# Another order of the work behind the linear attention, and the first softmax norms taken into its last turn

### What is the reference?

```python
x = x + _L0_attn_a_ref(_layernorm(x, axis=-1), wq, wk, wv, wo)       # linear attention, H=16, DH=128
x = x + _L0_ffn_ref(_layernorm(x, axis=-1), router_w, ..., out_b)    # 8 experts, top 2, gelu
x = x + _L0_attn_b_ref(_layernorm(x, axis=-1), Wq, bq, ..., bo)      # softmax attention, H=16, D=16
x = x + _L0_ffn_ref(_layernorm(x, axis=-1), router_w, ..., out_b)

# in _L0_attn_b_ref
q = _rope(proj(Wq, bq)); k = _rope(proj(Wk, bk)); v = proj(Wv, bv)
att = jnp.einsum('bhqd,bhkd->bhqk', q, k) / scale
att = jax.nn.softmax(jnp.where(causal, att, -jnp.inf), axis=-1)
y = jnp.einsum('bhqk,bhkd->bhqd', att, v)
```

### Which lines change?

The order of all slots behind the linear attention, and most of their banks, are new. It was laid by a search in which the durations of the instructions were altered at random by 5 per cent. Before, `score_max` and `score_exp` used the bank pairs at 0, 2 and 4; now they use those at 0 and 2 alone, and the banks 4, 5 and 6 are for the other slots. The experts of chunks 8 to 10 and the norms of chunk 11 of the second layer now stand among the exponentials; before, that was the case for chunk 8 and part of chunk 9.

The norms of softmax chunks 0 and 1, the turn of chunk 0 and its copy leave the text and stand in the last turn of the linear loop, on all four engines (`LB` is the softmax norm). The memset of `v_all` becomes a slot of its own, and the waits for the pads are split accordingly. The maxima of one unit are placed by 2 DMAs of two rows, not by 4 DMAs of one row.

```diff
-        ALL_AUX = 16 * 2 * HALVES
+        ALL_AUX = 16 * 2
 ...
         order_text = """
-            soft_stats0 casts0 base7 soft_moments0 soft_stats1 soft_rsqrt0 stats7 moments7 rsqrt7 soft_normalize0
-            soft_moments1 soft_turn0@0 soft_stats2 soft_rsqrt1 normalize7 soft_copy0 turn_norm7@1 qk0@0 pads0
...
-            score_exp53@0 exponent53 read_max69 score_exp54@0 exponent54 score_exp55@4 moments10 score_exp56@2 rsqrt10
...
-            expert61@2 gelu58 name15 mix57 expert62@6 mix58 gelu59 mix59 expert63@0 bias60 shares15 turn_mixed14@5
+            stats7 moments7 rsqrt7 qk0@1 v0@0 soft_turn1@6 soft_copy1 soft_stats2 soft_moments2 qk_bias0 soft_rsqrt2
+            normalize7 v1@2 cos0 turn_norm7@5 soft_normalize2 soft_turn2@4 qk1@6 copy_norm7 pads0 soft_stats3
...
+            score_max78@0 copy_max14 score_exp57@2 expert40@6 exponent57 score_exp58@2 mix37 read_max78
...
+            residual12 project13@2 bias63 base13 mix_two15 residual13 gelu62 mix61 base14 copy_mixed14 mix62
+            project14@4 gelu63 mix63 residual14 turn_mixed15@3 copy_mixed15 project15@3 base15 residual15
         """
@@ place_maxima @@
                 for h in range(2):
-                    for half in range(HALVES):
-                        row = h * P // 2 + AUX + half
-                        src = 32 * (u % 2) + (h * HALVES + half) * TILES
-                        sp.dma_start(qT_all[row:row + 1, pair, f * W:(f + 1) * W].bitcast(F32),
-                                     maxT[src:src + TILES, :]).then_inc(aux_ready[u], 16)
+                    row = h * P // 2 + AUX
+                    src = 32 * (u % 2) + h * HALVES * TILES
+                    sp.dma_start(qT_all[row:row + HALVES, pair, f * W:(f + 1) * W].bitcast(F32),
+                                 maxT[src:src + HALVES * TILES, :]).then_inc(aux_ready[u], 16)
@@ GpSimd, step1 @@
+                if is_known(lin, LAST):
+                    deviation(0, LB)
                 if lin is not None:
                     add_queries(lin, 3)
+                if is_known(lin, LAST):
+                    deviation(1, LB)
@@ GpSimd, behind the loop @@
+            def set_values():
+
+                pool.memset(v_all[:], 1.0).then_inc(v_set, 1)
+
             def pads():
-                pool.wait_ge(lin_res, NC)
                 pool.memset(q_stack[:, :, STACK - 1, :].bitcast(F32), 0.0).then_inc(pads_ready, 1)
                 pool.memset(k_stack[:, :, STACK - 1, :].bitcast(F32), 0.0).then_inc(pads_ready, 1)
-                pool.memset(v_all[:], 1.0).then_inc(pads_ready, 1)
                 pool.memset(max_halves[:].bitcast(F32), 0.0).then_inc(pads_ready, 1)
@@ ScalarE, step1 @@
+                if is_known(lin, LAST):
+                    scale_and_shift(0, 0, LB, 0)
                 if moe is not None:
                     mix_two(moe)
                     gelu(moe, 2)
+                if is_known(lin, LAST):
+                    copy_norm(0, LB, bank[LIN["xT"]])
@@
                 if lin is not None:
                     copy_queries(lin, 3)
                     copy_outputs(lin, 2)
+                if is_known(lin, LAST):
+                    scale_and_shift(1, 1, LB, 0)
@@ TensorE, lin_project @@
                     take("y", n)
+                    if is_known(n, LAST):
+                        pe.wait_ge(LB.s_xnT, 1)
@@ TensorE, step1 @@
                 if norm is not None:
                     lin_norm(norm)
+                if is_known(lin, LAST):
+                    transpose_norm(0, LB, take("xT", LAST))
@@ VectorE, step1 @@
+                if is_known(lin, LAST):
+                    soft_stats(0)
+                    moments(0, LB)
                 if lin is not None:
                     weigh(lin, 1)
                     turn_q(lin, 3)
@@
+                if is_known(lin, LAST):
+                    soft_stats(1)
+                    wait(dve, LB.s_shift, 1)
+                    moments(1, LB)
```

More of the change, by code:

```diff
@@ L290, in hybrid_block @@
[L290 to L294, removed]
@@ new lines, in hybrid_block @@
+            qk_bias1 pads1 soft_rsqrt3 choose7 low0 low1 qk2@4 v2@1 cos1 soft_normalize3 stack0@0 sin1 v_bias1
+            locate7 expert29@6 keep0 bias28 rot_add1 stack1@2 gelu28 casts0 v_bias2 name7 bias29 soft_stats4 shares7
+            soft_turn3@3 stack2@5 stack3@1 keep1 high2 expert30@0 high3 qk_bias2 soft_moments4 low2 low3 stack4@4
+            gelu29 soft_copy3 keep2 stack5@6 cos2 mix_two7 keep3 sin2 soft_stats5 bias30 mix29 stack6@2 qk3@3 keep4
+            rot_add2 keep5 keep6 stack7@4 soft_rsqrt4 high4 qk_bias3 expert31@5 high5 low4 low5 sin3 stack8@1 cos3
@@ new lines, in hybrid_block @@
+            stack9@6 bias31 soft_normalize4 gelu30 keep7 mix30 rot_add3 soft_turn4@0 v3@3 stack10@4 v_bias3 keep8
+            gelu31 soft_moments5 mix31 stack11@5 score_max0@2 soft_rsqrt5 base7 soft_copy4 keep9 high6 qk4@0
+            read_max0 low6 high7 keep10 low7 soft_stats6 stack12@1 soft_normalize5 keep11 qk_bias4 stack13@6 keep12
+            stack14@5 keep13 soft_moments6 sin4 cos4 stack15@0 keep14 score_max1@2 keep15 turn_mixed7@6 soft_turn5@4
+            read_max1 soft_rsqrt6 rot_add4 score_max2@0 read_max2 score_max3@2 read_max3 score_max4@0 copy_mixed7
@@ new lines, in hybrid_block @@
+            high8 v4@5 soft_copy5 soft_normalize6 read_max4 score_max5@2 low8 score_max6@0 v_bias4 read_max5 qk5@4
+            read_max6 score_max7@2 stage0 qk_bias5 score_max8@0 turn_max0@5 read_max7 stack16@4 project7@6 read_max8
+            copy_max0 keep16 high9 score_max9@2 score_max10@0 residual7 stage1 stack17@4 read_max9 v5@5 keep17
+            read_max10 soft_turn6@6 turn_max1@4 score_exp0@2 low9 sin5 soft_copy6 copy_max1 score_max11@0 exponent0
+            qk6@6 read_max11 cos5 soft_stats7 score_max12@0 stage2 soft_moments7 v_bias5 score_exp1@2 rot_add5
@@ new lines, in hybrid_block @@
+            soft_rsqrt7 clear0 read_max12 qk_bias6 exponent1 v6@4 stack18@5 clear1 score_exp2@2 score_max13@0 high10
+            keep18 stack19@6 exponent2 read_max13 turn_max2@5 stage3 v_bias6 weigh0 soft_normalize7 copy_max2 keep19
+            clear2 low10 score_exp3@2 score_max14@0 high11 exponent3 stack20@4 stack21@6 soft_turn7@5 read_max14
+            soft_copy7 low11 sin6 clear3 cos6 score_max15@2 score_exp4@0 qk7@5 read_max15 exponent4 keep20
+            turn_max3@4 rot_add6 soft_base0 copy_max3 keep21 score_exp5@2 score_max16@0 exponent5 stack22@4 stage4
@@ new lines, in hybrid_block @@
+            read_max16 clear4 weigh1 qk_bias7 clear5 keep22 high12 score_exp6@2 score_max17@0 exponent6 low12
+            stack23@5 read_max17 weigh2 clear6 score_exp7@2 high13 keep23 stack24@4 low13 exponent7 score_max18@0
+            keep24 weigh3 clear7 score_exp8@2 exponent8 clear8 cos7 read_max18 stack25@6 turn_max4@5 score_max19@0
+            keep25 stage5 read_max19 sin7 rot_add7 score_exp9@2 sums0 exponent9 stack26@4 v7@6 clear9 keep26
+            score_max20@2 score_max21@0 copy_max4 high14 read_max20 weigh4 v_bias7 read_max21 score_exp10@2 outs0@4
@@ new lines, in hybrid_block @@
+            stack27@5 turn_max5@6 exponent10 low14 stage6 score_exp11@0 copy_max5 clear10 score_max22@2 keep27
+            exponent11 turn_max6@6 read_max22 weigh5 clear11 copy_max6 high15 score_exp12@0 score_max23@2 exponent12
+            stack28@5 low15 read_max23 stack29@6 keep28 clear12 score_exp13@0 weigh6 exponent13 score_max24@2 stage7
+            divide0 weigh7 read_max24 clear13 score_exp14@0 sums1 stack30@4 exponent14 stack31@5 keep29
+            score_exp15@2 clear14 score_max25@0 exponent15 weigh8 read_max25 keep30 clear15 score_exp16@2 keep31
@@ new lines, in hybrid_block @@
+            score_max26@0 exponent16 weigh9 read_max26 clear16 score_max27@2 turn_max7@6 read_max27 score_max28@0
+            copy_max7 read_max28 score_exp17@2 weigh10 exponent17 score_exp18@0 clear17 score_max29@2 exponent18
+            outs1@6 read_max29 weigh11 clear18 score_exp19@0 divide1 score_max30@2 sums2 exponent19 read_max30
+            clear19 score_max31@0 read_max31 score_exp20@2 weigh12 exponent20 stage8 score_exp21@0 clear20
+            score_max32@2 exponent21 read_max32 clear21 score_exp22@0 exponent22 score_max33@2 read_max33 clear22
@@ new lines, in hybrid_block @@
+            score_max34@0 read_max34 score_max35@2 outs2@5 read_max35 score_max36@0 read_max36 score_max37@2
+            read_max37 score_exp23@0 turn_max8@4 exponent23 weigh13 divide2 copy_max8 clear23 score_max38@0 stage9
+            weigh14 read_max38 weigh15 score_max39@2 sums3 turn_max9@6 read_max39 outs3@5 score_exp24@0 divide3
+            copy_max9 exponent24 score_max40@2 read_max40 turn_out0@4 turn_out1@6 copy_out0 score_max41@0 read_max41
+            score_max42@2 out0@4 read_max42 score_max43@0 copy_out1 soft_residual0 score_exp25@2 read_max43 out1@6
@@ new lines, in hybrid_block @@
+            soft_base1 exponent25 stats8 score_exp26@0 moments8 soft_residual1 score_max44@2 rsqrt8 exponent26
```

(91 more changed lines are left out.)

108 lines of the change are left out of this document (10 added, 98 removed).

### What did one profiled run look like?

One profiled execution on the slowest core, in us unless ns is written; L12 is line 12 of the kernel. 1 busy time (PEld: TensorE's weight loads), 2 busy tenths in 40 slices (PEclk: granted clock), 3 DMA queues, 4 the chain that ended last, 5 costly groups with the idle time before them and its releaser, 6 DMA issues.

```text
span 591.5 us, 9285 instructions
## 1 busy us (share of the span) xinstructions
PE 545.3 (92%) x3032; PEld 367.3 (62%) x3032; DVE 381.2 (64%) x858; ACT 280.6 (47%) x532; POOL 228.7 (39%) x367
## 2 busy tenths in 40 slices
PE   4789999999999999999996999998989899999995
PEld 3457777786777777867775666554434334567873
DVE  4666556646465566464643679878688758359986
ACT  4553515434235153342141566775246575875553
POOL 2616307236063072360632874332113023135662
PEclk9999999999999999999998899999589989999997
DMA  8930000000000000000040000000000000000000
GB/s 265 403 146 1 1 1 2 1 0 2 1 1 0 1 2 1 1 1 2 0 125 18 2 0 2 2 3 4 1 2 3 2 1 2 2 1 10 19 19 27
DMA packets 8143, 15.90 MB, mean 27 GB/s; under 512 B 1568, under 2 KB 5280, under 8 KB 7584
## 3 DMA queue, kind: packets, MB, share of 16 engines
q1 hardware_dynamic: 8096, 15.31, 7.3%
HBM read 14.12 MB, written 1.05 MB: 26 GB/s over the span
## 4 chain that ended last, share of the span: by engine, by line
PE 69%; DVE 10%; issue 5%; ACT 5%; DMA 4%; POOL 4%; SPq 3%; DVEq 0%; POOLq 0%; ACTq 0%
PE banks L1047 9%; PE banks L951 7%; PE banks L953 7%; PE banks L952 7%; PE banks L1034 5%; PE banks L1017 5%; PE banks L1036 4%; PE banks L1025 4%; DVE max_part L1569 4%; PE banks L1249 4%; PE banks L945 3%; PE banks L1229 3%; PE banks L1205 3%; PE banks L1009 2%; ACT exps L884 2%
## 5 line engine op out<-in xcount | busy, mean ns | idle before, releaser
L1569 DVE TENSOR_REDUCE max_part<-banks 128x2 f32<-128x256 f32 (+2 forms) x96 | 86.8, 953 | 24.9 <-PE banks L1215 14.0
L884 ACT ACTIVATE exps<-banks 128x1024 f32<-128x1024 f32 (+1 forms) x80 | 71.5, 941 | 31.3 <-PE banks L1229 28.9
L778 ACT ACTIVATE gelus<-biased 128x512 f32<-128x512 f32 x64 | 40.1, 630 | 58.8 <-DVE biased L1425 51.1
L1047 PE MATMUL banks<-wo_sb,oT 128*128 128x256 f32 x256 | 59.0, 379 | 0.0
L951 PE MATMUL banks<-expert_high,moe_xnT 128*128 128x512 f32 x128 | 55.1, 430 | 0.0
L666 POOL TENSOR_SCALAR_AFFINE_SELECT exps<-exps 128x256 f32<-128x256 f32 (+1 forms) x48 | 23.3, 492 | 78.3 <-ACT exps L884 78.3
L1047 PEld LDWEIGHTS banks<-wo_sb,oT 128*128 128x128 f32 x256 | 47.6, 190 | 9.7 <-issue 4.3
L1425 DVE TENSOR_TENSOR biased<-banks,expert_bias 128x512 f32<-128x512 f32 x64 | 43.1, 685 | 16.3 <-PE banks L953 13.7
L571 POOL TENSOR_TENSOR q_rot<-rot_c,rot_s 128x512 f32<-128x512 f32 x32 | 43.3, 1353 | 25.9 <-DVE rot_c L1333 23.8
L953 PE MATMUL banks<-expert_high,moe_xnT_low 128*128 128x512 f32 x128 | 50.4, 394 | 0.0
L952 PE MATMUL banks<-expert_low,moe_xnT 128*128 128x512 f32 x128 | 50.0, 391 | 0.0
(11 more groups left out here) (158 smaller groups left out, 1173.2 us busy)
## 6 DMA issues: line engine op xcount, KB each, us to landing
wq_raw<-in_wqT SPq DMA_DIRECT2D x4, 512.0 KB, 7.5
expert_raw<-in_expert_w SPq DMA_DIRECT2D x1, 2048.0 KB, 13.7
wo_sb<-in_woT SPq DMA_DIRECT2D x1, 2048.0 KB, 18.4
wkv_raw<-in_wkvT SPq DMA_DIRECT2D x2, 512.0 KB, 5.4
intra_sb<-in_intra SPq DMA_DIRECT2D x1, 1024.0 KB, 8.8
expert_bias<-in_expert_b SPq DMA_DIRECT2D x1, 1024.0 KB, 14.5
qT_all<-maxT SPq DMA_DIRECT2D x64, 2.0 KB
out<-xs SPq DMA_DIRECT2D x8, 128.0 KB, 1.7
```

The source lines that it names most:

```text
L884: act.activation(exps[:, i % EXPS, :, 0:n * len(pairs)], home("score_exp", i)[:, :, 0:n * len(pairs)], ACT.Exp).then_inc(exp_done, 1)
L1047: last = pe.matmul(bank[LIN["y"]][:, 0:D], oT[:, h, :], wo_sb[:, h, :], start=(h == 0), stop=(h == H - 1))
L1569: last = dve.tensor_reduce(max_part[:, u, :, k, t % TILES], scores[:, :, at:at + n], AX.X, ALU.max)
```

### How long did it take before?

| | |
|---|---|
| time, median of 3 runs | 591.07 us (589.95 to 593.55) |
| profiled execution, its own time | 593.26 us |
| its span | 591.5 us |
| mean granted TensorE clock | 0.972 |
| PE busy | 545.3 us (92%) |
| DVE busy | 381.2 us (64%) |
| ACT busy | 280.6 us (47%) |
| POOL busy | 228.7 us (39%) |

### Faster or slower?

The kernel now needs 1.6% less time.

The changed kernel takes 582.25 us (median, 581.71 to 584.15) beside 592.11 us for the kernel before: a ratio of 0.9842, 95% interval 0.98 to 0.9884. That is 9.9 us faster by the medians, and 9.4 us by the ratio. The profiled execution took 582.74 us, with a span of 581.0 us and a mean granted TensorE clock of 0.987 (0.972 before).

A forecast was written before the change was run, and what follows sets the result against it. TensorE was taken to bound nearly all of the changed stretch, so its idle time and lowered clock count. Sum: 591 - 4.5 - 1.2 + 1 - 1.5 - 4 = about 581 us, range 571 to 590.

The forecast's parts named there:

- The seam: Between linear part and qk0: norming chunk 0 early cuts TensorE's wait from 5.24 to about 0.7 us, saving 4.5 us.
- The clock behind the seam: In the 4 us after the idle stretch, at clock 0.60: without the gap 1 to 1.5 us comes back.
- One microsecond for waits of the added norm work: In the last linear turn: added norm work on DVE, ACT and POOL costs 1 us in small waits.
- The placed maxima: In the exponentials, TensorE waits 4.3 us for them; half the DMAs per unit and another order return about 1.5 us.
- The middle: In the 40 us from 400: experts moved from the tail fill TensorE's gaps, credited 4 us despite two bank pairs.
- the strongest way to a slower kernel: In the exponentials, two bank pairs make 80 pieces wait 0.2 us more each, 16 us, giving 597 us.
- The tail: In the last 31 us: TensorE's 6.8 us idle mostly stays, since the last chunk's chain is the same.

### Why the time was predicted rightly, and which steps of it were wrong

The forecast was 581 us, faster, in a range of 571 to 590; measured were 582.25 us beside 592.11 before (ratio 0.9842). The sum came out, but not each of its terms: one was wrong, one could not be resolved, one was not isolated, and one rested on an incomplete cause. That they added up this well is partly luck.

**Main cause.** Expert work of the second layer was moved from the end of the kernel into gaps of TensorE among the scores, and the first softmax norms no longer leave TensorE idle behind the linear part. In the profiled executions the stretch behind the last weighted sum fell from 66.7 to 52.2 us, while the stretch of the scores, which took that work in, grew only from 177.0 to 180.9 us. TensorE's idle time fell from 46.2 to 36.6 us in all. With the 58 slots of experts 36 to 43 moved behind the last weighted sum again the kernel took 611.71 us, and the stretch of the scores did not get shorter (180.65 us): there the experts are free. About half of the 29.5 us lost goes with the crude order of that kernel's end, as the kernel before needs 14.9 us less for nearly the same work there.

The gain of 9.4 us by the ratio has two parts. The new order, with the early norms put back as slots, takes 586.54 us (ratio 0.991), so the order gives 5.3 us. The norms of softmax chunks 0 and 1 in the last linear turn give the other 4 us. How the order's 5.3 us divide among its places was not isolated. One of them is at the seam between the linear part and the slots: with the casts of the masks later the gap was 3.29 us in place of 5.24. And much of the 5.3 us comes with the clock: executions at the same mean granted clock of 0.983 took 588.12 us with the order alone, 589.7 to 590.1 us before and 584.15 us with the whole change. These are one, four and one executions, so the sizes are rough.

**The seam, the place between the linear part and the slots, priced at 4.5 us of idle time and 1.2 us of clock: about right in size, reason incomplete.** That is 5.7 us, less the 1 us charged for the added work; measured were 4 us. The prediction said that once chunk 0 is normed early, TensorE "goes straight on to qk0 and v0", the projections of the first softmax chunk, and blamed the whole gap on the late residual. In the changed kernel TensorE does go on: 0.56 us idle instead of 5.24, and a clock of 1.00 instead of 0.60 from 326 to 330 us. But two things beside the residual held it. About 2 of the 5.24 us were the casts of the masks, which stood ahead of the norm on ScalarE and waited for a DMA. And the early norm alone, in the old order, took 593.9 us (ratio 1.0038): no gain at all, because the turn of another norm that was not ready stood ahead of qk0 and TensorE waited there 5.22 us. With qk0 and v0 moved ahead of it the kernel took 590.01 us (ratio 0.9958). So the term belongs to the early norm and the order together. With the early norm taken out of the changed kernel 4 us were lost; put into the old order alone it brought nothing.

**The clock behind the seam, priced at 1 to 1.5 us: about right.** The same eight products of qk0 and v0 took 4.33 us in the kernel before, 4.54 and 5.28 us in the two kernels with a gap of 3.29 and 5.22 us ahead of them, and 2.82 us in the changed kernel. So 1.5 to 2.5 us hung on the gap beyond its own length. From 326 to 330 us the granted clock was 0.50 in the kernel with the early norm alone and 1.00 in the changed one, TensorE's two levels, 1.2 and 2.4 GHz; the Trainium skill names the same two levels in "TensorE: Matmul & The Clock Gate", section "Part 1: The HAM clock gate". Further on the prediction named the clock of 0.79 in the 40 us from 400 but gave it no price of its own. Over the scores the clock went from 0.94 to 0.97, and the executions at equal clock leave about 4 of the 9.9 us to it, the seam included.

**One microsecond for waits of the added norm work in the last linear turn: wrong, it was nothing.** The last product of the turn came 0.81 us later in the changed kernel's trace (319.44 against 318.63), but a matmul ahead of the first added instruction was late by the same 0.81 us (299.28 against 298.47; the added work starts at 299.64). The added turn of 0.38 us was taken up by a wait that shrank from 0.39 to 0.17 us.

**The placed maxima, 1.5 us: mechanism right, effect on the time not resolved.** TensorE's waits for them went from 4.7 us to none. With four DMAs put back in the changed kernel 2.1 us of them returned, and the time was 584.25 us, a ratio of 0.9875 (0.9839 to 0.9911) that overlaps that of the changed kernel.

**The middle, 4 us: right sign, size not isolated, and the balance behind it far larger on both sides than assumed.** The order as a whole gave 5.3 us, which also holds the later casts and the halved DMAs. The prediction charged the loss of the third bank pair lightly and named it as the strongest way to a slower kernel, at 0.2 us for each of 80 pieces, 16 us. TensorE's waits for the readers of the pairs did rise, from 3.5 to 8.7 us between 345 and 500 us, and to 17.1 us up to the end once the experts were gone from between the scores. There a third pair for 18 of the 64 scores behind expert 35 brought back 8.6 us of time, over the scores with a higher clock (0.96 against 0.93) and the same idle time (19 us). The changed kernel itself was not run with a third pair, so what the lost pair costs in it is not shown. The lost pair did not decide the outcome, as the experts use the time between the scores: with them TensorE was idle 3.5 us in the 90 us from 460 us, without them 19.4 us.

**The tail, idle time left unchanged in the last 31 us: right.** 7.2 us idle, beside 6.8 before.

### What carries over to other kernels?

Work that is moved early pays only when the engine that waits reaches it next: in a fixed order, look at what stands ahead of the freed instruction and when that becomes ready, not only at the wait that the profile names. Buffers and filler are one account: with fewer banks for a producer and its readers, other ready work between them hides the waits. Here the fastest kernel had only two pairs, and where that work was taken away a third pair brought back 7 to 9 us. So change both together and test each alone. Work moved from a loosely packed end into a stretch where the bounding engine waits can be free there: the stretch of the scores took 181 us with and without eight experts in it. A sum of terms that comes out right says little about the terms; here one term of 5.7 us was zero when made alone.

### What the hardware did that was not expected

Behind a gap of 5.22 us, eight products that take 2.82 us at full clock took 5.28 us. The clock also fell where no gap was that long. In the old order with the early norm and with qk0 and v0 moved ahead, the gaps were 0.56, 1.78 and 0.85 us; the granted clock from 326 to 330 us was 0.57, and five expert products in a row took 0.63 us each, where they take 0.39 us at full clock. In the changed kernel it fell among the scores, where from 400 to 413 us no single wait of TensorE was above 0.81 us:

```profile
408.00:412.00 4.00, 2.76 (x20) 0.94 (x18) 3.25 (x6) 2.65 (x3) 0.84 (x2) 1.00 0.00 0
412.00:416.00 4.00, 3.89 (x26) 2.63 (x26) 3.14 (x5) 0.00 (x0) 0.64 (x1) 0.51 0.00 0
```

From 408 to 412 us, before it fell, TensorE was busy 2.76 us, and its waits from 400 to 413 us were 0.45, 0.81, 0.67 and 0.47 us. All four were waits for the readers of the score banks. That these waits brought the clock down is likely, but no run changed them alone.

The same kernel's time moves with the clock from one execution to the next: in 21 executions the kernel before took 589.7 to 590.1 us at a mean clock of 0.983 and 593.8 to 596.0 us at 0.969. One DMA of two rows took about as long to issue as one of a single row: 1.27 us for two issues against 2.42 us for four.
